# First pixels and embedding weights in three pieces each, the filter's spectrum formed before the embeds

### What does this kernel compute?

```python
h = einsum("bnd,ed->bne", patches(x), tok_W) + tok_b          # 576 tokens, 768 -> 192
n = layernorm(h)
x_proj, z_proj, v1, v2 = split(n @ w_in + b_in, 4)
filt = (pos_basis @ w_filt + b_filt).T                        # depends on weights alone
conv = depthwise_conv1d(x_proj, filt)                         # 36 taps wide, over the sequence
h = h + (conv * v1 * v2 * silu(z_proj) + short_conv3(n)) @ w_out + b_out
n = layernorm(h)
g = top2(softmax(n @ router_w + router_b))
h = h + sum_e g[e] * (gelu(n @ w1[e] + b1[e]) @ w2[e] + b2[e])
```

### Which lines change?

Tile 0 of the pixels and the embedding's weights come in three pieces each, with a semaphore for each piece. The pack that holds the filter's basis and weights (106 KB) is the first transfer of SyncE's queue. `filter_spectrum` is called ahead of `embed(0)` on TensorE, and ahead of the first `deviation` on ScalarE. Six warm-up products are left of nine.

```diff
-WARM = 9
+WARM = 6
+THIRDS = 3
...
-            load_x(0, (0,))
-            load_x(0, (1,))
+            sp.dma_start(pk65[:, :], rows65).then_inc(ld_65, 16)
+            for k in range(THIRDS):
+                c = slice(k * KP // THIRDS * 128, (k + 1) * KP // THIRDS * 128)
+                sp.dma_start(x_s[:, c], xt[:, c]).then_inc(ld_x0[k], 16)
             load_x(1)
             load_x(2)
             load_x(3)
             sp.dma_start(win_s[:, :, :], win).then_inc(ld_win, 16)
             load_x(4)
-            sp.dma_start(pk65[:, :], rows65).then_inc(ld_65, 16)
...
         def _(act):
-            act.dma_start(tokw_s[:, :KP // 2, :], tokw[:, :KP // 2, :]).then_inc(ld_tokw, 16)
-            act.dma_start(tokw_s[:, KP // 2:, :], tokw[:, KP // 2:, :]).then_inc(ld_tokw_rest, 16)
+            for k in range(THIRDS):
+                c = slice(k * KP // THIRDS, (k + 1) * KP // THIRDS)
+                act.dma_start(tokw_s[:, c, :], tokw[:, c, :]).then_inc(ld_tokw[k], 16)
             act.dma_start(pk128[:, :], rows128).then_inc(ld_128, 16)
...
             load_table(ACT.Sqrt)
+            filter_spectrum()
             deviation(0)
             deviation(1)
...
             load_table(ACT.Silu)
-            filter_spectrum()
...
-                pe.wait_ge(ld_x[t], 16)
-                if t == 0:
-                    pe.wait_ge(ld_tokw, 16)
+                if t > 0:
+                    pe.wait_ge(ld_x[t], 16)
                 if t >= 2:
                     pe.wait_ge(h_ready, t - 1)
                 for k in range(KP):
-                    if t == 0 and k == KP // 2:
-                        pe.wait_ge(ld_x0_rest, 16)
-                        pe.wait_ge(ld_tokw_rest, 16)
+                    if t == 0 and k % (KP // THIRDS) == 0:
+                        pe.wait_ge(ld_x0[k * THIRDS // KP], 16)
+                        pe.wait_ge(ld_tokw[k * THIRDS // KP], 16)
...
+            filter_spectrum()
             embed(0)
             embed(1)
             embed(2)
...
             transpose(0, 2, 2, tr_done)
-            filter_spectrum()
             project(0)
```

More of the change, by code:

```diff
@@ L199, in build @@
         bank = [ctx.enter_context(nc.psum_tensor(f"bank{i}", [128, 512], f32)) for i in range(8)]
-        ld_tokw, ld_win, ld_128, ld_65, ld_108, ld_late, ld_b2, ld_binx, ld_sel, stored = map(
-            sem, ["ld_tokw", "ld_win", "ld_128", "ld_65", "ld_108", "ld_late", "ld_b2", "ld_binx", "ld_sel", "stored"])
+        ld_win, ld_128, ld_65, ld_108, ld_late, ld_b2, ld_binx, ld_sel, stored = map(
+            sem, ["ld_win", "ld_128", "ld_65", "ld_108", "ld_late", "ld_b2", "ld_binx", "ld_sel", "stored"])
         ld_w1, ld_w2 = ([sem(f"ld_{n}_{q}") for q in range(PIECES)] for n in ("w1", "w2"))
-        ld_x0_rest, ld_tokw_rest = sem("ld_x0_rest"), sem("ld_tokw_rest")
+        ld_x0, ld_tokw = ([sem(f"ld_{n}_{k}") for k in range(THIRDS)] for n in ("x0", "tokw"))
         ld_x = [sem(f"ld_x{t}") for t in range(NT)]
@@ L301, in _, with load_x @@
         def _(sp):
-            def load_x(t, halves=(0, 1)):
+            def load_x(t):
                 s, n = TT[t]
-                c = slice(KP * s + halves[0] * KP // 2 * n, KP * s + (halves[-1] + 1) * KP // 2 * n)
-                done = ld_x0_rest if halves == (1,) else ld_x[t]
-                sp.dma_start(x_s[:, c], xt[:, c]).then_inc(done, 16)
-            load_x(0, (0,))
-            load_x(0, (1,))
+                c = slice(KP * s, KP * (s + n))
+                sp.dma_start(x_s[:, c], xt[:, c]).then_inc(ld_x[t], 16)
+            sp.dma_start(pk65[:, :], rows65).then_inc(ld_65, 16)
+            for k in range(THIRDS):
+                c = slice(k * KP // THIRDS * 128, (k + 1) * KP // THIRDS * 128)
+                sp.dma_start(x_s[:, c], xt[:, c]).then_inc(ld_x0[k], 16)
             load_x(1)
```

### What does the profiler show before the change?

The page is one execution under the profiler, slowest core; times in us unless marked ns, Lnnn a source line. Parts: engine busy times, 40 slices in busy tenths (PEclk is TensorE's granted clock), DMA queues, the critical chain, the costliest instruction groups (busy, mean ns, idle before and its releaser), DMA issues. The chain is left out here.

```text
span 114.2 us, 2188 instructions
## 1 busy us (share of the span) xinstructions
PE 104.3 (91%) x748; PEld 95.4 (84%) x748; DVE 80.0 (70%) x252; ACT 57.7 (51%) x136; POOL 37.1 (32%) x47
## 2 busy tenths in 40 slices
PE   5999995999998399999897899999999999999980
PEld 2499974879887389998695789999999999999980
DVE  2017896589999742804698679986568777988890
ACT  2201648998047590071949982564552555544300
POOL 8000010487300680898049994680000000000000
PEclk9999999999999965559999999999999999999997
DMA  2999999910000000000000000000001000000002
GB/s 48 394 416 378 333 397 395 368 52 3 0 0 3 0 6 0 0 0 0 0 0 0 6 0 0 6 3 0 0 15 59 0 0 0 0 0 9 0 0 86
DMA packets 4272, 8.49 MB, mean 74 GB/s; under 512 B 529, under 2 KB 1958, under 8 KB 4262
## 3 DMA queue, kind: packets, MB, share of 16 engines
q1 hardware_dynamic: 3766, 7.55, 18.5%
q10 hardware_dynamic: 432, 0.79, 1.9%
q0 software_dynamic: 64, 0.02, 0.1%
HBM read 7.92 MB, written 0.44 MB: 73 GB/s over the span
## 5 line engine op out<-in xcount | busy, mean ns | idle before, releaser
L550 ACT ACTIVATE x_s<-bank,pk 128x256 f32<-128x256 f32 (+1 forms) x36 | 17.9, 497 | 27.9 <-PE bank L909 27.9
L786 DVE TENSOR_TENSOR gmhl<-x_s,gmhl 128x256 fp32r<-128x256 f32 (+1 forms) x54 | 20.6, 412 | 13.6 <-ACT gmhl L564 13.6
L909 PE MATMUL bank<-xth,w_h 128*128 128x256 f32 (+1 forms) x72 | 23.0, 323 | 0.5 <-ACT x_s L550 0.5
L909 PE MATMUL bank<-xtl,w_h 128*128 128x256 f32 (+1 forms) x72 | 21.1, 306 | 0.0
L1113 PE MATMUL bank<-w_hl,gmhl 128*128 128x192 f32 (+1 forms) x74 | 20.2, 273 | 0.0
L1112 PE MATMUL bank<-w_hl,gmhl 128*128 128x192 f32 (+1 forms) x74 | 20.2, 273 | 0.0
L1111 PE MATMUL bank<-w_hl,gmhl 128*128 128x192 f32 (+1 forms) x74 | 20.1, 271 | 0.0
L798 DVE SCALAR_TENSOR_TENSOR h_s<-bank,gt,h_s 128x192 f32<-128x192 f32 (+1 forms) x47 | 17.4, 408 | 0.5
L909 PEld LDWEIGHTS bank<-xth,w_h 128*128 128x128 f32 x72 | 14.4, 201 | 1.6 <-ACT x_s L550 1.2
L564 ACT ACTIVATE gmhl<-x_s 128x256 fp32r<-128x256 f32 (+1 forms) x36 | 15.6, 437 | 0.0
L909 PEld LDWEIGHTS bank<-xtl,w_h 128*128 128x128 f32 x72 | 14.4, 200 | 0.0
(11 more groups left out here) (134 smaller groups left out, 207.3 us busy)
## 6 DMA issues: line engine op xcount, KB each, us to landing
stage<-w SPq DMA_DIRECT2D x6, 384.0 KB, 10.2
stage<-w SPq DMA_DIRECT2D x6, 288.0 KB, 12.3
x_s<-xt SPq DMA_DIRECT2D x3, 384.0 KB, 6.7
win_s<-win SPq DMA_DIRECT2D x1, 768.0 KB, 8.9
tokw_s<-tokw ACTq DMA_DIRECT2D x2, 288.0 KB, 4.7
x_s<-xt SPq DMA_DIRECT2D x3, 192.0 KB, 4.7
out<-h_s SPq DMA_DIRECT2D x4, 96.0 KB, 1.7
pkl<-late SPq DMA_DIRECT2D x1, 192.0 KB, 9.9
```

The source lines that it names most:

```text
L550: nc.scalar.activation(ge[:, i % GE_RING, :w], bank[6 + i % 2][:, :w], ACT.Gelu, bias=par_s[:, P_B1 + j:P_B1 + j + 1]).then_inc(gelu_done, 1)
L786: last = v.tensor_tensor(gmhl[:, i % RING, dst], whole[:, src], gmhl[:, i % RING, src].bitcast(f32), ALU.subtract)
L909: last = mm(dst, a, b, start=start and k == 0, stop=stop and k == len(terms) - 1)
```

### What were the times without the change?

| | us |
|---|---|
| median of 3 runs (lowest, highest) | 116.99 (116.29, 117.21) |
| the profiled execution's own time | 116.23 |
| its span in the profile | 114.2 |
| TensorE busy | 104.3 (91%) |
| VectorE busy | 80.0 (70%) |
| ScalarE busy | 57.7 (51%) |
| GpSimd busy | 37.1 (32%) |

### What happened to the run time?

New time over old: 0.9601, so faster.

The first comparison gave 112.41, 112.21, 115.95 and 118.88 us for the changed kernel against 116.29, 116.99, 117.21 and 117.41 us before. The ratio of the two kernels was measured as 0.9601, with a 95% interval of 0.9516 to 0.9686: faster by 4%, where I forecast 116.7 us, within 1% of the kernel before.

The account below looks back on a forecast made before the run. The prediction took VectorE's chain to set the 19.71 us point, after which TensorE hardly stops and so sets the end. It summed 116.99 + 0 + 0 + 0.1 - 0.4 = 116.7 us, 115.6 to 117.8 in 8 of 10 cases.

Parts of the forecast that it names:

- What moves the start of the dense stretch at 19.7 us moves the end: TensorE from 19.71 to about 36.8 us: it hardly stops there, so a shift of 19.71 us, set by VectorE, shifts the end.
- a chance of 0.24: Whole kernel: chance given to faster by over 1%, including the case that the half-clock stretch around 41 to 50 us shortens.
- The spectrum's four products worth nothing at their old place: TensorE at 16.75 us: removing these 0.82 us mainly lengthens the 1.26 us gap before 19.71 us, worth 0.
- In front they cost nothing either, and the basis would not land late: TensorE's front: the spectrum, some 1.2 us, replaces three warm-ups, 1.34 us; embed 0 still starts near 5.2 us, about 0.
- The transfers cost 0.1 us: Front transfers: the 106 KB basis delays later pixels and weights by 0.26 us, of which +0.1 counts for VectorE's start.
- The sum: Whole kernel: 116.99 + 0 + 0 + 0.1 - 0.4 = 116.7 us.
- ScalarE's copy of 0.47 us between others' work gives back 0.4 us: ScalarE at 20.57 us: losing the copy between a table load and copies that others wait for counts -0.4 us.
- The slower case I named: Front: late basis stalls TensorE after six warm-ups, clock rises a microsecond later, about 118.0 us; slower by over 1%: 0.16.

### Why was the prediction wrong?

The main cause of the measured 4% is TensorE's clock. In both kernels TensorE stands still for 2.0 us until about 38.5 to 39 us, waiting for VectorE. In 39 of 44 executions of the kernel before and 12 of 18 of the changed one its granted clock then falls to half. In the compared pair of traces it stayed at 0.50 from 41 to 51 us before, and at 1.00 after; the changed kernel had reached the end of the gap 0.18 us later than the kernel before, and ended 4.0 us earlier. From the end of the gap to the end of the span every trace at full clock takes 71.2 us, in six traces of five kernels; the five traces with the fall take 75.4 or 76.7 to 76.8 us. With eight idle products in that gap the clock never fell, in sixteen executions of three kernels, and the kernel before took 111.77 us instead of 117.05. An execution that escapes the fall takes about 112 us in either kernel (111.97 before, 112.35 changed, medians). The ratio of 0.96 compared escaped executions of the changed kernel with fallen ones of the kernel before.

Point by point:

- **"What moves the start of the dense stretch at 19.7 us moves the end": the step that failed.** The dense stretch is where TensorE works almost without a stop until 36.8 us, and it starts with VectorE's normalised tile. The step holds only while the clock stays the same. The page showed the half-clock stretch, and the prediction mentioned that it might become shorter, but gave it no price in the sum and let it hide in a chance of 0.24. The stretch was by far the largest term: 4 to 5 us, where all others were below 1 us. I took three executions of before within 1 us of each other for one certain level. Of 44 executions 4 took 111.8 to 112.0 us, one 113.2 us and 39 took 115.3 to 117.5 us. That the first comparison caught two escaped executions of the changed kernel and none of before was in good part luck, as the later counts show.
- **The spectrum's four products worth nothing at their old place: held.** They stood ahead of a wait for VectorE, and that wait grew from 1.26 to 1.74 us when they left.
- **In front they cost nothing either, and the basis would not land late: held.** In four traces of the changed kernel the spectrum began at 3.71 us, straight behind six warm-ups, and the first embed at 4.61 to 5.08 us, against 4.99 to 5.18 us in three traces of before. Where it began early that bought nothing, since its pieces came no sooner.
- **The transfers cost 0.1 us: mis-sized.** I divided the 106 KB of the basis by the rate of transfer and got 0.26 us, of which I counted 0.1. With the transfers alone changed, and the gap filled, the kernel took 112.58 us against 111.77 us for the filled kernel before, though on another chip: 0.8 us. TensorE waited 0.32, 0.75 and 0.18 us for pieces and for tile 1, and VectorE, whose chain carries the stage, then waited for the second embed, 0.16 to 0.39 us in the five traces with the new transfers and not at all in the three of before. My sum looked at VectorE's first start alone, which hardly moved in the first pair of traces (8.28 to 8.35 us). The arrival of VectorE's tile at 19.71 us moved by 0.56 us in that pair and by 0.91 us between the two filled kernels. The sum also took the rate as unchanged. From 5 to 8 us the transfers moved 400 to 408 GB/s in the six traces with the old pieces and 326 to 369 GB/s in the five with the new ones. Over 3 us that is short by some 0.3 to 0.6 us of transfer at the old rate, an estimate from these rows, and the 0.26 us of the basis comes on top. How much of the cost is the basis, how much the added issues ahead of tile 1, and how much the smaller pieces wasn't tried apart.
- **ScalarE's copy of 0.47 us between others' work gives back 0.4 us: held.** From the start of the dense stretch to the end of the gap the traces show 19.13 us with the copy in its old place and 18.76 us with it moved, 0.37 us.
- **The sum.** I had -0.3 us for the change with an unchanged clock. Measured with the gap filled it is +0.77 us (111.77 to 112.54, six executions each). Unfilled executions of like mean clock say +0.3 to +0.7 us: 111.92 against 112.22 us without the fall (4 and 6 executions), 115.62 against 116.34 us at 0.955 (13 and 2), 116.05 against 116.39 us at 0.948 or 0.949 (7 and 2), and 117.25 against 117.87 us at 0.935 to 0.937 (13 and 5). The sign was wrong, by the term of the transfers.
- **The slower case I named** (TensorE stands still behind six warm-ups, and the clock rises later) isn't what a trace here shows: in all four the spectrum followed without a wait. The changed kernel's two slowest executions, 118.68 and 118.88 us, have a mean granted clock of 0.922, lower than any of before (0.935), so they are slow mainly by the clock.

Is the changed kernel better at escaping? 6 of its 18 executions did, 5 of 44 before; such a difference comes about by luck in 5% of cases, and without the first comparison, which raised the question, in 17% (4 of 14 against 5 of 39). The kernel before with nothing but a delay of 1.08 us at VectorE's start escaped in 5 of 12. So the new front isn't needed for more escapes, and moving the gap relative to the clock's own timing is the likelier reason. In the five traces with the fall the gap ended at 38.49 to 39.13 us, in the three without it at 39.03, 39.23 and 39.70 us. This is argued from shares and a few traces, not shown. The falls of the five traces came 0.1, 0.6, 0.6, 0.9 and 2.1 us after the end of the gap, so the same gap meets the clock's timing at various points. The Trainium skill says in "TensorE: Matmul & The Clock Gate", section "What's actually happening", that the window over which the clock's monitor looks at TensorE is free-running and does not restart with the kernel. The traces agree as far as they go, in that one unchanged kernel fell in 39 executions and not in 5 others.

Over all executions the means are 115.63 us (18 of the changed kernel) and 115.98 us (44 of before). Drawing such samples again from the measured times puts the difference between -1.6 and +0.9 us in 95% of draws. What the change brings on average is open; what it costs an execution at an unchanged clock is 0.3 to 0.8 us.

### What carries over to other kernels?

When a page shows a stretch at half clock, price it first: find the idle time of TensorE just ahead of it, and ask whether a change moves, shortens or fills that. Here 1.9 us of products that nobody reads were worth 5.3 us, and a change that costs 0.3 to 0.8 us could pass for a gain of 4%. Kernels whose executions have two levels of time have to be compared level by level, or with the clock held up in both. And a transfer put ahead of others is to be followed to every tile behind it, not only to the first one.

### What did the hardware show that I had not expected?

- A gap of 2.0 us on TensorE was followed by the fall of the clock in 39 of 44 executions; filled to 0.33 us or less it was never. Between the gap and the fall TensorE works on products of 108x72 and transposes; whether a fall needs them too wasn't tried. The half clock then lasts far longer than the gap: 10.2 us in the first trace of the kernel before, 13.7 us in the one of 117.39 us, though TensorE was 100% busy from 41 to 50 us in both. The windows of TensorE in the second show its end:

```profile
50.00:51.00 1.00, 1.00 (x7) 0.50 0.00 0
51.00:52.00 1.00, 1.00 (x6) 0.50 0.00 0
52.00:53.00 1.00, 1.00 (x5) 0.61 0.00 0
53.00:54.00 1.00, 1.00 (x8) 1.00 0.00 0
```

- Whether it falls is not the program's alone to decide: the same kernel takes 111.8 us or 117.5 us.
- DMA engines that are as busy can move less. From 5 to 8 us their busy share was 1.05 with the old pieces at 400 to 408 GB/s, and 0.97 to 1.05 with the new pieces at 326 to 369 GB/s, in six and five traces. Which part of the new order does it isn't shown.
- A slower kernel can look faster in six executions: with 1.08 us of delay the median was 114.60 us, with 115.64 us for the kernel without it beside them. Six more gave 117.66 against 115.65 us, so that such a median says little.
